# A language-model tower on one core: PSUM banks moved from the attention scores to the shared small products

## The diff under test

The score tiles get two banks in place of three, and the shared small products three in place of two; the eight banks of PSUM stay full. The spare list is renumbered for the shorter list of score banks, `ctx_ps` joins it as number 4, and the last row's first expert product goes there, behind a wait for the last read of the context.

```diff
-S_BANKS, ST_BANKS, SH_BANKS = 3, 2, 2
+S_BANKS, ST_BANKS, SH_BANKS = 2, 2, 3
...
          ("y0", B - 1): 4, ("y1", B - 1): 0, ("y2", B - 1): 1, ("y3", B - 1): 2,
-         ("q1", 0): 3, ("k1", 0): 4}
+         ("q1", 0): 2, ("k1", 0): 3}
...
             if (name, b) in SPARE:
-                return (s_ps + st_ps)[SPARE[name, b]]
+                return (s_ps + st_ps + [ctx_ps])[SPARE[name, b]]
             return sh_ps[PLACE[name, b] % SH_BANKS]
...
                 pe.wait_ge(p_done, NT * B)
+                if b == B - 1 and name == "y0":
+                    pe.wait_ge(ctx_read, PAIRS * B)
                 if b == B - 1 and name != "y0":
```

## The program it belongs to

```python
h = tok(x)                                    # (8, 512, 64)
xn = layernorm(h)
q, k = einsum('btd,hrd->bhtr', xn, Q), einsum('bud,hrd->bhur', xn, K)   # 8 heads, 32 wide
attn = softmax(einsum('bhtr,bhur->bhtu', q, k) / sqrt(64), axis=-1)
ctx = einsum('bhtu,bud->bhtd', attn, xn)
h = h + einsum('bhtd,hde->bte', ctx, VO)
xf = layernorm(h)
Hd = gelu(xf @ W1 + b1)                       # 256 wide
probs = softmax(Hd @ Wg + bg); e = argmax(probs)
out = h + probs[e] * (Hd @ Wd[e] + bd[e])
```

## Where the time went without the edit

| what | before |
|---|---|
| median of 3 runs | 464.36 us (464.31 to 464.76) |
| the profiled execution's own time, its span | 464.41 us, 462.6 us |
| TensorE matmuls busy | 439.1 us, 95% |
| VectorE, ScalarE, GpSimd busy | 330.5 us (71%), 236.7 us (51%), 194.6 us (42%) |
| busy in 216 to 268 us: TensorE, VectorE, ScalarE | 51.73, 39.82, 29.37 of 52.00 us |
| 256 score tiles, first and last start | 25.7 us, 410.8 us |
| idle time of TensorE before score tiles, put down to maxima | 12.7 us in 27 waits (weight loads among them) |

### One profiled run, no edit

How to read it: one execution, slowest core, us unless ns; L and a number is a source line. 1 busy time by engine, 2 the same in 40 slices (tenths; PEclk the granted TensorE clock), 3 DMA queues, 4 the chain that set the end, 5 groups by cost and what they waited for, 6 DMA issues and landing times.

```text
span 462.6 us, 7365 instructions
## 1 busy us (share of the span) xinstructions
PE 439.1 (95%) x2053; PEld 254.7 (55%) x2053; DVE 330.5 (71%) x901; ACT 236.7 (51%) x454; POOL 194.6 (42%) x278
## 2 busy tenths in 40 slices
PE   7788899999999999999999999999999899989994
PEld 6764465556645656565555555565554456444551
DVE  2587669786677778587777878687777667671647
ACT  1144555656645573457645573457544473457430
POOL 5384014431436424682437424772037314541471
PEclk9998999999999999999999999999999899999998
DMA  6153242432222224133223223132213222100000
GB/s 140 42 128 96 59 102 72 112 76 73 68 72 72 69 65 102 30 85 74 74 56 80 71 70 95 38 91 60 69 36 81 68 68 71 48 3 1 13 0 23
DMA packets 24532, 30.66 MB, mean 66 GB/s; under 512 B 9084, under 2 KB 11372, under 8 KB 24492
## 3 DMA queue, kind: packets, MB, share of 16 engines
q1 hardware_dynamic: 22668, 27.34, 23.5%
q0 software_dynamic: 1536, 2.46, 2.4%
q10 hardware_dynamic: 288, 0.39, 0.4%
HBM read 4.09 MB, written 1.05 MB: 11 GB/s over the span
## 4 chain that ended last, share of the span: by engine, by line
PE 73%; DVE 12%; issue 7%; POOL 4%; ACT 3%; DMA 0%; ACTq 0%; POOLq 0%; DVEq 0%
PE ctx_ps L957 24%; PE st_ps L946 10%; PE s_ps L934 10%; PE sh_ps L1063 8%; PE sh_ps L1033 6%; DVE neg_max L633 4%; PE sh_ps L1048 3%; PE sh_ps L988 3%; PE sh_ps L964 2%; PE sh_ps L992 2%; DVE sq L686 1%; PE sh_ps L993 1%; PE s_ps L1063 1%; DVE raw_q L700 1%; PE sh_ps L978 1%
## 5 line engine op out<-in xcount | busy, mean ns | idle before, releaser
L459 ACT ACTIVATE prob<-st_ps 128x512 f32<-128x512 f32 x256 | 138.5, 593 | 103.9 <-PE st_ps L946 101.4
L633 DVE TENSOR_REDUCE neg_max<-s_ps 128x1 f32<-128x512 f32 x256 | 165.4, 682 | 17.8 <-PE s_ps L934 17.5
L957 PE MATMUL ctx_ps<-prob,xa 128*64 128x512 f32 x512 | 126.2, 615 | 0.0
L934 PE MATMUL s_ps<-kst,qst 96*128 96x512 f32 x256 | 108.5, 465 | 2.1 <-DVE neg_max L633 1.8
L946 PE MATMUL st_ps<-qst,kst 98*128 98x512 f32 x256 | 83.3, 403 | 1.5 <-ACT prob L459 1.5
L382 POOL TENSOR_TENSOR zsum<-z 128x256 f32<-128x256 f32 x31 | 22.5, 725 | 111.0 <-DVE z L732 111.0
L957 PEld LDWEIGHTS ctx_ps<-prob,xa 128*64 128x64 f32 x512 | 31.6, 138 | 61.1 <-issue 43.0
L934 PEld LDWEIGHTS s_ps<-kst,qst 96*128 96x128 f32 x256 | 46.3, 190 | 25.5 <-DVE neg_max L633 10.8
L946 PEld LDWEIGHTS st_ps<-qst,kst 98*128 98x128 f32 x256 | 48.5, 191 | 15.9 <-ACT prob L459 4.7
L1063 PE MATMUL sh_ps<-wd,hid 128*128 128x512 f32 x96 | 46.9, 611 | 0.1
L368 POOL TENSOR_TENSOR rstd<-var,half 128x4 f32<-128x4 f32 x16 | 16.5, 1030 | 67.4 <-DVE var L678 67.4
(11 more groups left out here) (126 smaller groups left out, 522.1 us busy)
## 6 DMA issues: line engine op xcount, KB each, us to landing
qst<-raw_q SPq DMA_DIRECT2D x189, 64.0 KB, 2.0
kst<-raw_k SPq DMA_DIRECT2D x183, 64.0 KB, 2.0
out<-res SPq DMA_DIRECT2D x8, 128.0 KB, 1.7
qst<-shift_t SPq DMA_DIRECT2D x62, 4.0 KB
rows<-emb,idx POOLq DMA_INDIRECT x32, 2.9
wd<-WdT SPq DMA_DIRECT2D x1, 512.0 KB, 5.3
w_raw<-weights SPq DMA_DIRECT2D x2, 240.0 KB, 4.3
kst<-raw_k ACTq DMA_DIRECT2D x6, 64.0 KB, 2.1
```

Source lines behind the costliest of these rows:

```text
L459: AC.activation(prob[:, t % P_BUFS, :], st_ps[t % ST_BANKS][:, :], ACT.Exp, scale=-1.0).then_inc(p_done, 1)
L633: V.tensor_reduce(neg_max[:, n:n + 1], s_ps[(NT * b + n) % S_BANKS][:, :], AX.X, ALU.min).then_inc(max_done, 1)
L934: PE.matmul(s_ps[k % S_BANKS][:, :], qst[b % 2][0:3 * R, h, c * P:(c + 1) * P], kst[b % 2][0:3 * R, h, :], start=True, stop=True).then_inc ...
L957: last = PE.matmul(ctx_ps[d * C:(d + 1) * C, :], xa[b % 2][:, c, :], prob[:, (2 * m + d) % P_BUFS, :], start=(c == 0), stop=(c == J - 1))
```

## On the chip

New time over old: 1.047, so slower.

The changed kernel takes 486.61 us (median of 4 runs, 486.08 to 488.54) against 464.56 us of the kernel before in the same runs: a ratio of 1.047 (95% interval 1.043 to 1.051), 22 us slower. Computed and moved is the same; VectorE, ScalarE and GpSimd are busy for as long as before (331.4, 236.4 and 194.7 us).

What follows compares the result with a forecast made beforehand. TensorE was taken to bound the kernel, its matmuls filling 51.73 of 52.00 us; 0.86 + 0.53 + 0.3 = 1.7 us per row over about six rows, some 10 us, gave 473.5 us, range 467.0 to 479.0.

Steps and rivals of the forecast that it cites:

- Direction and mechanism: Score products of each step: with two banks the fourth waits for the second tile's maximum, not the first's; slower, chance 0.85.
- The third bank for small products: Behind q1: removes the value product's 0.28 us wait, but the step's last score product still starts later, +0.53 us net.
- the start: Start and first row: no loss counted, the first row being limited by VectorE anyway.
- The loss of a regular row: About six rows of regular order, repeating every 51.6 us: 1.7 us each, some 10 us, less a little for overlap.
- The two steps behind q0 and k0 and behind the third expert product: Two steps of a regular row, taken as similar to the one behind q1: 0.3 us together, an estimate.
- The steps with the first value product and after it: Last score product delayed 0.57 us in the first step, 0.86 us in the next; overlapping, so 0.86 us for both.
- The step behind q1: The value product's 0.28 us wait goes, but the last score product starts at 267.24, not 266.71: +0.53 us net.
- The two steps left of a row: Remaining steps of a regular row, given no term in the forecast's sum.
- The end: End of the program: only changes banks and should not move.

## Review

### Why the prediction was wrong

Forecast were 473.5 us, 467 to 479; measured 486.6.

The main cause of the measured outcome is that a score product with two banks must wait for the maximum of the tile two back, and VectorE ends that maximum too late. With the maxima taken over half of the keys, which cut one from 684 to 418 ns, two score banks cost 5.5 us over three (463.6 against 458.0 us); with the full maxima they cost 22 us (486.6 against 464.6).

**Direction and mechanism: right.** The prediction said slower, since D, the last of the four score products A to D of a step, would wait for the maximum of B in place of that of A. The timeline of the changed kernel shows these waits, and the score products' idle time put down to maxima rose from 1.8 to 17.1 us.

**The third bank for small products gives nothing net: right.** The prediction said that the 0.28 us which the bank saves behind q1, the second projection of the queries, would be lost again in front of D. With two score banks and that bank left idle the kernel took 485.0 us, with it 486.6, in overlapping intervals; behind q1 D loaded its weights at 230.64 us without the bank and at 230.65 us with it.

**The step that failed: the start.** The prediction counted no loss in the first row, as it "is limited by VectorE anyway". The start and that row made 9.9 us of the 22: by ScalarE's fourth copy of the context, the last of the first row, the changed kernel is 9.86 us behind the kernel before. That VectorE bounds a stretch does not mean that it is never idle in it: in the kernel before it was busy for 24.91 of the 32 us from 28 to 60 us. With two banks it is made to wait for score tiles which in turn wait for it: for those that started from 20 to 60 us it waited 9.2 us where it had waited 4.7. And products that other engines need stand in TensorE's list behind a score product which waits for its bank. The chain of waits of the changed kernel shows it (start us, length, what):

```profile
51.55 0.99 DVE sq L686 x4
52.54 0.02 issue
52.56 0.30 DVE xs L690
52.87 0.02 issue
52.89 0.49 DVE xs L694
53.38 0.61 DVE neg_max L633
54.00 0.04 issue
54.04 0.80 PE s_ps L936
54.84 1.71 PE sh_ps L980 x8
56.55 0.85 PE s_ps L936 x2
```

One score product waits until 54.04, for a maximum which VectorE reaches only after it has normalised the next row's input, and eight transposes of a later row's embeddings (line 980) stand behind it and start at 54.63 us on the timeline. The weight load of that score product had waited 2.16 us. In the kernel before it waited 0.28 us, and the eight transposes ran from 48.20 us, while VectorE was still normalising (47.72 to 49.55 us). In front of this stretch, by the start of the context products before it (46.82 against 43.09 us), the changed kernel was 3.7 us late; by those behind it (57.88 against 51.77 us) it was 6.1 us late. With three score banks in the start and the first row alone the kernel took 479.2 us, its eight transposes ran from 47.94 us, and 9.0 of the 9.9 us lost by the end of that row were gone from its trace.

Part of the 9.9 us is a lower clock. The granted clock was 0.50 from 45 to 50 us, thus 1.2 GHz, after a stretch from 40 to 45 us in which TensorE had been busy for 3.82 of 5.00 us with four waits for maxima in it; the kernel before, busy for 3.57 of these 5.00 us, had 0.85 behind them. In the next two stretches of 5 us it was 0.84 and 0.77. The eight transposes in the chain above took 1.71 us, and 0.88 us elsewhere at the full clock; three groups of neighbours in the chain took 2.50 us in place of 1.44: an estimate of 1.9 us, from these durations. About 0.9 us more at the first copy of the context goes with a dip of that one execution, to 0.82 from 20 to 25 us, before any score product: with two score banks and the other bank left idle, where the clock did not dip there, the first copy was 5.18 us late and not 6.10. By the ninth copy both kernels were equally late (12.13 and 12.18 us), so in these two profiles the dip adds nothing to the 22 us and shifts up to 0.9 us between the start and the next row. Of the whole loss, 19 to 20 us stand at equal clock: executions with a mean granted clock of 0.985 or 0.986 took 484.6 and 485.1 us with two score banks and one bank idle, and 465.1 to 466.0 us before the change.

The Trainium skill, page "TensorE: Matmul & The Clock Gate", part 1, names two states of that clock, 1.2 and 2.4 GHz. The trace agrees: eight context products took 3.61 us of the chain at the low clock and 1.87 us at the full one.

**The loss of a regular row: nearly right in sum, by luck, and wrong in its parts.** Forecast 1.7 us a row and some 10 us in all; measured 2.0 us a row (from the fourth to the 24th copy of the context, of which a row has four: 9.93 us in five rows) and, with 1.9 us in the last two rows, 11.8 us in all. Two steps lie between two copies. By these pairs, in rows 3 to 5, where a row loses 2.1 to 2.2 us, one term was 0.9 us too small and another 0.4 us too large:

- The two steps behind q0 and k0 and behind the third expert product, forecast 0.3 us, measured 1.24 us. This term was put in without a reading of those steps. Behind the third expert product it is 1.0 us alone: from the context products to the last pair of transposed scores the step takes 6.98 us in place of 5.96. VectorE there first evicts the expert product, takes A's maximum, then makes the shift, and only then takes B's, for which D waits until 266.47 us. D's weight load there, and below it those of C and D in the same step of the kernel before:

```profile
266.47 0.19 PEld L936 LDWEIGHTS s_ps<-kst,qst 96*128 96x128 f32 x1 [1.06 <-DVE neg_max L633]
```

```profile
249.54 0.30 PEld L934 LDWEIGHTS s_ps<-kst,qst 96*128 96x128 f32 x2
```

- The steps with the first value product and after it, forecast 0.86 us, measured about 0.4 us. D's old wait for A's maximum in the first of the two went away, since TensorE came later and VectorE was ready: the delay had already been paid one step earlier, where D had waited 1.05 us. In the second D did wait, as forecast, but 0.4 us and not 0.86.
- The step behind q1, forecast 0.53 us, measured 0.5 us.
- The two steps left of a row, forecast nothing, measured nothing (-0.04 us).

**The end: right.** It was forecast not to move, and the difference stays at 21.67 us from the last copy of the context to the end of the span.

### What to carry to other kernels

A bank of a stream is held from the issue of its product to the end of its reader; count for each product when the reader of the bank that it reuses ends, in every step of the period and in the start, before a bank is taken away. Where a product waits for a bank, price also what stands behind it in its engine's list: here eight transposes ran 6.4 us later than before, in a stretch that was 3.7 us late. A wait that a new bank removes is worth something only if the next product on that engine is not held by the same reader, as here, where 0.3 us moved from one product to the next.

### What the runs showed of the hardware

In the profiled executions of the two kernels with the maxima taken over half of the keys the granted clock stayed at 0.99 or 1.00 from 20 to 50 us (with three score banks it then dipped to 0.67 from 50 to 55 us), where the kernel before had 0.80 and 0.85 from 40 to 50 us and the changed one 0.50 from 45 to 50 us. With two score banks the low clock of that stretch was gone with the shorter maxima; with three it only came later. One execution of each does not show that the length of a reduction on VectorE sets the clock of TensorE.

The clock also dipped to a mean of 0.97 from 340 to 400 us in the profiles of the kernels before and after and of the one with three score banks in the start and the first row, and stayed at 1.00 in the other three. So a difference between two profiles in that stretch is not to be put down to the banks; the counts by row above use rows 1 to 5 for that reason.
